# First queries split by VectorE and tokens rounded ahead of the keys in a two-layer cross-attention kernel

**Profile.** One profiled execution on the slowest core, in us unless ns is written; L12 is line 12 of the kernel. 1 busy time (PEld: TensorE's weight loads), 2 busy tenths in 40 slices (PEclk: granted clock), 3 DMA queues, 4 the chain that ended last, 5 costly groups with the idle time before them and its releaser, 6 DMA issues. The chain is left out here.

```text
span 546.0 us, 9862 instructions; the slowest of 8 cores (539.1 to 546.0 us)
## 1 busy us (share of the span) xinstructions
PE 513.6 (94%) x3494; PEld 337.8 (62%) x3494; DVE 379.3 (69%) x1009; ACT 298.1 (55%) x401; POOL 277.9 (51%) x160
## 2 busy tenths in 40 slices
PE   3699999899999999999999999999999999999995
PEld 1488788787676676665489987555455545545321
DVE  0554324447777878762669874999888998988765
ACT  0422222215665656674033324159999889998890
POOL 0311111104898979996510005438769658685731
PEclk9798999999999999999989999999999999999999
DMA  7941128812653545740757644663141341400001
GB/s 206 282 163 58 59 85 194 192 58 76 141 136 81 138 99 121 180 160 4 217 196 195 199 132 60 122 197 40 23 61 16 46 45 16 61 2 0 2 1 38
DMA packets 27550, 56.00 MB, mean 103 GB/s; under 512 B 4877, under 2 KB 16974, under 8 KB 25582
## 3 DMA queue, kind: packets, MB, share of 16 engines
q1 hardware_dynamic: 20302, 47.90, 37.2%
q10 hardware_dynamic: 7200, 7.48, 4.3%
HBM read 36.50 MB, written 7.02 MB: 80 GB/s over the span
## 5 line engine op out<-in xcount | busy, mean ns | idle before, releaser
L1683 DVE CUSTOM_DVE_ANT_0 tile_b<-l_psR,maskN 128x400 f32<-128x400 f32 (+1 forms) x256 | 132.8, 570 | 16.3 <-PE l_psR L1813 15.4
L1593 POOL TENSOR_TENSOR l_pt<-l_pt,l_maskT 128x1024 f32<-128x1024 f32 x45 | 106.3, 2394 | 52.9 <-ACT l_pt L1636 52.9
L873 DVE TENSOR_REDUCE l_acc<-l_psR 128x1 f32<-128x424 f32 (+1 forms) x160 | 87.2, 589 | 21.8 <-PE l_psR L981 21.3
L718 POOL TENSOR_TENSOR l_pair_sums<-l_pt 128x1024 f32<-128x1024 f32 x31 | 73.6, 2381 | 22.5 <-ACT l_pt L810 21.8
L810 ACT ACTIVATE l_pt<-l_psB 128x1024 f32<-128x1024 f32 x64 | 65.4, 1026 | 26.7 <-PE l_psB L1006 11.6
L1651 ACT ACTIVATE l_pt<-l_pt 128x1024 f32<-128x1024 f32 (+1 forms) x76 | 78.2, 1060 | 2.9 <-DVE l_pt L1709 1.4
L1813 PE MATMUL l_psR<-split_w,qst 64*128 64x400 f32 (+1 forms) x256 | 69.2, 410 | 1.0 <-DVE l_acc L1683 0.5
L1813 PEld LDWEIGHTS l_psR<-split_w,qst 64*128 64x128 f32 x256 | 36.4, 183 | 48.2 <-DVE l_acc L1683 35.9
L709 POOL TENSOR_TENSOR l_tok<-hT,l_tok 128x1024 fp32r<-128x1024 f32 (+1 forms) x9 | 18.2, 2024 | 93.5 <-ACT l_tok L786 93.5
L1867 PE MATMUL l_psO<-l_pt,V 128*32 128x512 f32 (+1 forms) x416 | 59.3, 604 | 0.7 <-ACT l_pt L1651 0.4
L969 PE MATMUL l_psB<-l_wvs,l_tok 128*128 128x512 f32 (+1 forms) x204 | 53.5, 418 | 4.5 <-DVE l_wvs L832 4.5
(11 more groups left out here) (164 smaller groups left out, 829.8 us busy)
## 6 DMA issues: line engine op xcount, KB each, us to landing
l_kst<-l_later_keys SPq DMA_DIRECT2D x36, 264.1 KB, 4.3
mid_w<-in_w SPq DMA_DIRECT2D x32, 256.0 KB, 3.5
l_later_keys<-tile_c ACTq DMA_DIRECT2D x21, 256.0 KB, 3.2
split_w<-proj SPq DMA_DIRECT2D x48, 100.1 KB, 4.0
l_kst<-proj SPq DMA_DIRECT2D x12, 264.1 KB, 4.2
l_qst<-proj SPq DMA_DIRECT2D x64, 32.0 KB, 2.0
maskN<-in_maskN SPq DMA_DIRECT2D x2, 800.5 KB, 8.5
hT<-in_ctxT SPq DMA_DIRECT2D x2, 800.0 KB, 17.4
```

Source lines behind the costliest of these rows:

```text
L718: pool.tensor_tensor(pair_sums[:, i, :], pt[:, (full - 1) % NPT0, :], pt[:, full % NPT0, :], ALU.add).then_inc(s_pairs, 1)
L873: dve.tensor_reduce(acc[:, h % 2, qt, c:c + 1], psR[:, ring[at] % NR, 0:w], AX.X, ALU.max).then_inc(s_red, 1)
L1593: pool.tensor_tensor(probabilities(n, r), probabilities(n, r), mask_of(t, r), ALU.add).then_inc(s_padd, 1)
L1683: dve.tensor_tensor_reduce(junk[:, n % 2, 0:hi - lo], bank(at)[:, 0:hi - lo], maskN[:, qt % QT, lo:hi], 1.0, -3e38, ALU.add, ALU.max, acc[ ...
```

**Timings so far.**

| what | us |
|---|---|
| median of 3 runs | 544.93 (544.75 to 545.08) |
| the profiled execution | 547.82 |
| its span, core 0, the slowest | 546.0 |
| spans of the eight cores | 539.1 to 546.0 |
| PE busy, core 0 | 513.6 (94%) |
| DVE, ACT, POOL busy | 379.3, 298.1, 277.9 |

**Task.**

```python
# layer 0, per batch element (x: 512 latents, context: 1601 tokens, width 512, 16 heads)
h = concatenate([context, x], axis=1)
q = x @ q_w + q_b
kv = h @ kv_w + kv_b                      # keys and values, interleaved
attn = softmax(where(mask, q k^T / 32, -inf))
out = rmsnorm(attn v @ out_w + out_b + x) * postnorm_w
y = gelu(out @ mlp_w1 + b1) @ mlp_w2 + b2 + x
# layer 1 (32 query heads, 8 key heads of width 16), keys and values from the context alone
q = y @ Wq + bq ; k = context @ Wk + bk ; v = context @ Wv + bv
attn = softmax(q k^T / sqrt(16) + mask)
result = layernorm(attn v @ Wo + bo + y) * gamma + beta
```

**Modification.** Layer 0: in the hand-written order the tokens' first rounding U(0) goes between K(0,0) and its two parts, so that ACT rounds the tokens before it takes K(0,0) (DVE and POOL have no item that changes places). Behind K(0,0) PE gets three more products of the same operands (six passes) into the bank `psO`, which are not used.

Middle and ramp: the factor 1/4 of the queries moves from their activations to the activation that writes the transposed tokens (`x1T`, L1202). For groups 0 and 1 ACT makes only the high part; the low part is one DVE step straight from the bank (`low_queries`): group 0 after the zeroing of `qst` and before value sum 6, group 1 between value sums 7 and 8. POOL loses both subtractions and keeps the setting to one. A new semaphore `s_qlo` takes their place in the waits of SP and ACT; ACT's wait for an earlier split goes. In the ramp only the factor goes.

```diff
--- before.py
+++ after.py
@@ -290,7 +290,7 @@
 def plan_layer0():
 
     keys = [(k, 0, c) for c in FIRST_CHUNKS[1:] for k in ("K", "Ka", "Kd")] + [(k, 0) for k in ("Q", "Qa", "Qd")]
-    first = [("K", 0, 0), ("Ka", 0, 0), ("Kd", 0, 0), ("U", 0), ("I",)]
+    first = [("K", 0, 0), ("U", 0), ("Ka", 0, 0), ("Kd", 0, 0), ("I",)]
     a = [[(k, h, qt, c) for k in "AT"] for h in (0, 1) for qt in range(QT) for c in range(5)]
     for h in (0, 1):
         a[5 * QT * (h + 1) - 1].append(("N", h))
@@ -948,6 +948,8 @@
                     mm = pe.matmul(psM[:, 0:hi - lo], w[:, weight_slot(g), ko * P:(ko + 1) * P], hT[:, ko, lo:hi],
                                    start=(ko == 0), stop=(ko == KO - 1))
                 mm.then_inc(s_m, 1)
+                for ko in range(3 * (item == ("K", 0, 0))):
+                    pe.matmul(psO[:, 0:hi - lo], w[:, weight_slot(g), ko * P:(ko + 1) * P], hT[:, ko, lo:hi], start=True, stop=True)
 
             elif k == "J":
                 pe.wait_ge(s_wk1, 16)
@@ -1093,7 +1095,7 @@
     s_mn1, s_c1, s_low = (sem("l1_" + n) for n in ("maskN_in", "bc_in", "maskP_bounded"))
     s_mp = [sem(f"l1_maskP_in{i}") for i in range(2)]
     s_k1 = [sem(f"l1_k_in{i}") for i in range(KSLOTS)]
-    s_first, s_place_in = sem("l1_first_q_in0"), sem("l1_place_in")
+    s_first, s_place_in, s_qlo = sem("l1_first_q_in0"), sem("l1_place_in"), sem("mid_queries_split")
     s_w = [sem(f"mid_mlp_w_in{i}") for i in range(NW)]
     s_v, s_vfree, s_s, s_sfree = (sem("mid_" + n) for n in ("v_full", "v_free", "s_full", "s_free"))
     s_pre, s_y, s_ssq, s_rs, s_yn = (sem("mid_" + n) for n in ("pre", "y", "ssq", "rs", "yn"))
@@ -1132,7 +1134,7 @@
         sp.wait_ge(s_split, 4 - EARLY_J)
         copy_keys(sp, kst, k1, 0, s_k1)
         sp.wait_ge(s_zeros, 1)
-        sp.wait_ge(s_split, kq[("Q", 0)])
+        sp.wait_ge(s_qlo, 1)
         copy_first_queries(sp, qst, q1, 0, 0, s_first)
 
     @block.gpsimd
@@ -1147,21 +1149,15 @@
         pool.wait_ge(s_rs, 1)
         pool.tensor_tensor(rs[:, :], rs[:, :], mhalf[:, :], ALU.pow).then_inc(s_rs, 1)
         for item in for_act:
-            if item[0] not in "JQ":
-                continue
-            n = kq[item]
+            n = kq.get(item)
             if item[0] == "J":
                 lo, hi = PR0[item[1]], PR0[item[1] + 1]
                 pool.wait_ge(s_sfree, na[item])
                 pool.tensor_tensor(k1[:, 1, lo:hi], val[:, n % 2, 0:hi - lo], k1[:, 0, lo:hi].bitcast(F32), ALU.subtract).then_inc(s_split, 1)
                 continue
-            if item == ("Q", 0):
-                pool.wait_ge(s_h, NF)
-                for i in range(KSLOTS):
-                    pool.memset(kst[:, i, :].bitcast(F32), 1.0).then_inc(s_ones, 1)
-            high, low = (q1[:, item[1], part, :] for part in (0, 1))
-            pool.wait_ge(s_sfree, na[item])
-            pool.tensor_tensor(low, val[:, n % 2, 0:L], high.bitcast(F32), ALU.subtract).then_inc(s_split, 1)
+        pool.wait_ge(s_h, NF)
+        for i in range(KSLOTS):
+            pool.memset(kst[:, i, :].bitcast(F32), 1.0).then_inc(s_ones, 1)
 
     @block.scalar
     def _(act):
@@ -1178,16 +1174,11 @@
                 mm.then_inc(s_sfree, 1)
 
             elif k == "Q":
-                m = kq[item]
-                if m > 2:
-                    act.wait_ge(s_split, m - 2)
                 act.wait_ge(s_pre, 1)
-                for out in (q1[:, i, 0, :], val[:, m % 2, 0:L]):
-                    mm = act.activation(out, src[:, 0:L], ACT.Identity, bias=bqs[:, i:i + 1], scale=D1 ** -0.5)
-                mm.then_inc(s_sfree, 1)
+                act.activation(q1[:, i, 0, :], src[:, 0:L], ACT.Identity, bias=bqs[:, i:i + 1]).then_inc(s_sfree, 1)
                 if i == 0:
                     act.wait_ge(s_zeros, 1)
-                    act.wait_ge(s_split, m)
+                    act.wait_ge(s_qlo, 1)
                     copy_first_queries(act, qst, q1, 1, 0, s_first)
 
             elif k == "H":
@@ -1200,7 +1191,7 @@
             else:
                 dst = nTs[0] if k == "T" else x1T
                 act.activation(dst[:, :, i * P:(i + 1) * P], src.rearrange("p (k n) -> p k n", k=KO),
-                               ACT.Copy).then_inc(s_sfree, 1)
+                               ACT.Copy, scale=1.0 if k == "T" else D1 ** -0.5).then_inc(s_sfree, 1)
 
     @block.vector
     def _(dve):
@@ -1278,7 +1269,16 @@
         for t in range(EARLY_V, EARLY_V + 2):
             values(t)
         dve.memset(qst[:, :, :].bitcast(F32), 0.0).then_inc(s_zeros, 1)
-        for t in range(EARLY_V + 2, T1 - RAMP_V):
+        def low_queries(g):
+            dve.wait_ge(s_sfree, na[("Q", g)])
+            dve.scalar_tensor_tensor(out=q1[:, g, 1, :], in0=psS[:, na[("Q", g)] % 2, 0:L], scalar=bqs[:, g:g + 1],
+                                     in1=q1[:, g, 0, :].bitcast(F32), op0=ALU.add, op1=ALU.subtract).then_inc(s_qlo, 1)
+
+        low_queries(0)
+        values(EARLY_V + 2)
+        values(EARLY_V + 3)
+        low_queries(1)
+        for t in range(EARLY_V + 4, T1 - RAMP_V):
             values(t)
 
     @block.tensor
@@ -1611,8 +1611,8 @@
                 act.wait_ge(s_ramp, n)
                 if g != RAMP_Q[0]:
                     act.wait_ge(s_q, RAMP_Q.index(g))
-                act.activation(q1[:, g, 0, :], psB[:, n % 4, 0:L], ACT.Identity, bias=keep["bqs"][:, g:g + 1], scale=D1 ** -0.5)
-                act.activation(value, psB[:, n % 4, 0:L], ACT.Identity, bias=keep["bqs"][:, g:g + 1], scale=D1 ** -0.5)\
+                act.activation(q1[:, g, 0, :], psB[:, n % 4, 0:L], ACT.Identity, bias=keep["bqs"][:, g:g + 1])
+                act.activation(value, psB[:, n % 4, 0:L], ACT.Identity, bias=keep["bqs"][:, g:g + 1])\
                    .then_inc(s_ramped, 1)
 
             elif item[0] == "v" and item[2]:
```

**Predicted.** TensorE works back to back in layer 0 except for 4.53 us idle before V(0) on core 0, behind keys, tokens, POOL, DVE. Core gains of 0 to 3.2, taken as 2.0: 544.93 - 2.0 = 542.9 us, range 540.8 to 545.2.

**Outcome.** The kernel needs nearly the same time, 0.3% less.

Over 15 executions each, the kernel before has a median of 545.36 us and the changed one 544.11. Executions in which cores of a die ran at a lower granted clock are left out of all comparisons (three of the changed kernel here, at 559 to 560 us; over all jobs 7 of its 33 and 8 of 92 of the kernel before, which does not settle whether the change makes them more frequent). The ratio is 0.997, 95% interval 0.9957 to 0.9982: 1.6 us faster, between 1.0 and 2.3. The forecast was 2.0 faster, at 542.9. The profiled execution of the changed kernel took 543.02 us.

What follows compares the result with a forecast made beforehand.

Steps and rivals of the forecast that it cites:

- The sum: Whole kernel: gains of 3.2 on core 0 and 0 on core 5, 2.0 us taken for the slowest core; chance 0.55.
- V(0): Layer 0's opening: the first value unit would start at 17.2 us, 2.0 earlier on core 0.
- the second of the two cases: Where weights landed early, POOL is last and V(0) starts about 5.3 us after the tokens' landing.
- first DVE step at 0.7: Sign in the opening: VectorE's first step on the value weights takes 0.7 us instead of 2.26.
- Filler: Three extra products after K(0,0), six passes: 2.2 to 4.2 us, lower end taken, with V(0) and V(1) at full clock.
- The gate: Ahead of K(0,1): it waits for VectorE's step for K(1,0), no earlier than 2.6 us after POOL's end.
- K(0,1) by 27.5 on core 0: Sign in the opening that the prediction is wrong: K(0,1) starts by 27.5 us there; 28.4 was expected.
- Gate takes nearly all: Rival at K(0,1): slowest core hangs on the tokens' landing, some 0.3 us gained, 544.6; chance 0.18.
- Still cold: Rival in the opening: extra products do not hold the clock, core 0 gains 2.0 instead of 3.2, 543.7; chance 0.10.
- All of it: Rival at K(0,1): mask steps precede POOL, the 0.81-clock stretch shrinks too, 4.4 us gained, 540.5; chance 0.08.
- More time at 0.81: Rival: warmer PEs bring a second stretch at 0.81 of the clock, costing 2.8 us, 545.7 to 547.4; chance 0.09.
- The middle: Query low parts moved to VectorE and the factor moved: taken at zero, bounds -0.1 and +0.3 us.

Runs made afterwards that it cites:

- before_again: The kernel before, unchanged, timed and profiled once more: ratio 1.0004 to the kernel before.
- order_only: The kernel before with only the tokens' rounding moved ahead of the keys, without the extra products: ratio 0.9962 to the kernel before.
- gate_off: The changed kernel with VectorE's mask steps one value unit later, behind its step for K(1,0): ratio 0.9933 to the kernel before.
- after_again: The changed kernel, unchanged, run again in the second job: ratio 0.9971 to the kernel before.
- after_third: The changed kernel, unchanged, run again in the third job: ratio 0.9942 to the kernel before.
- opening_only: The kernel before with the change's opening (tokens ahead of keys, three extra products), middle as before: ratio 0.9945 to the kernel before.
- opening_again: The change's opening with the middle as before, run again in the third job: ratio 0.9954 to the kernel before.
- mid_only: The kernel before with only the change's middle and ramp, opening as before: ratio 0.9992 to the kernel before.
- filler_only: The kernel before with only the three extra products after K(0,0), keys still ahead of tokens: ratio 0.9982 to the kernel before.

**Why the prediction came out right, and where its steps were off.**

**The sum.** Forecast 2.0 faster at the slowest core, in a range of 540.8 to 545.2; measured 1.6 (1.0 to 2.3) in the first comparison, 1.6 and 3.2 in its two repeats, by their ratios (0.9971 and 0.9942, of 545). Over the mean of the cores it is 2.1 and 2.8. The size was right, but not every term of it, and in part by luck. The sum took a core that gains nothing, core 5, as the slowest one, and set 2.0 between its 0 and the 3.2 of core 0. Core 5 stood at its gate because the second token chunk was rounded late in that profile (median over cores 22.5 us; 20.2 to 21.5 in the other twelve). In before_again K(0,1) starts 5.8 to 7.2 us after POOL's end on seven of eight cores, far from the gate. The gain at K(0,1) that the sum should have started from is 3.4 at the median (below), and less of it arrives.

**V(0).** "17.2, or 5.3 after the tokens' landing": on cores 1, 2, 4 and 6 it was 5.30 or 5.31 after that landing, 0.7 after POOL's end, and DVE's first step was still held there (0.83 to 1.30 us). So the second of the two cases that the prediction named holds on half of the cores. The sign "first DVE step at 0.7" came on the other four alone. Core 0 was not bound by POOL: V(0) at 15.21 followed the weights' first low part (14.38 + 0.69) and the extra passes. The value weights had landed there by 13.70, well ahead of the 15.6 of the earlier trace rows. The median moved to 15.4, from 17.4 (before) or 18.3 (before_again), against 2.0 forecast for core 0; it follows the landing of the first tokens, which differs between profiles. The 1.28 of the table load fell behind the tokens' landing as forecast (9.42, released by the DMA). The Trainium skill, "ScalarE: Activation LUTs" (What ACT_TABLE_LOAD costs), adds a drain of about 1.38 us: the row shows the next activation at 10.72, 0.02 after the load's end at 10.70, so nothing of it is seen where ACT had been idle.

**Filler.** Six passes took 2.40 on core 0, near the lower end of 2.2 to 4.2 that was chosen. The clock held at 1.00 and V(0), V(1) took 5.69, forecast 5.8. order_only shows that without the filler five of eight cores run V(0) cold.

**The gate.** The mechanism was right on half of the cores, its size off by a little: on core 0 POOL ends at 21.78 + 2.20 = 23.98, and K(0,1) starts 2.36 later at 26.34, not 2.6. The forecast put the held step at the identity's cast; here it is the mask step L848, 3.05 instead of 0.99, which starts 0.01 after POOL's and ends 0.86 after it. In gate_off the same step, without POOL beside it, takes 0.99. I had named K(0,1) by 27.5 on core 0 as a sign that I was wrong. It did start earlier, and for a reason that was an assumption of the sum: the second token chunk is rounded at 20.64 on core 0 here and at 22.51 in the first profile, and the gate moves with it. Nothing shows that the change causes this: the median over cores of that rounding is 22.5 us in the first profile and 20.2 to 21.5 in the other twelve, changed or not. The relation to POOL's end is what could be forecast, not the absolute time.

On cores 1, 3, 5 and 6 of the changed kernel DVE is first, and POOL is held instead. Core 1 (timeline):

```profile
22.45 0.99 DVE L848 TENSOR_SCALAR l_V<-l_V 32x1601 f32<-32x1601 int32 x1 [0.20 <-DMA l_V<-in_mask]
22.61 2.90 POOL L709 TENSOR_TENSOR l_tok<-hT,l_tok 128x1024 fp32r<-128x1024 f32 x1 [7.64 <-ACT l_tok L786]
...
24.02 1.64 DVE L851 TENSOR_SCALAR proj<-l_V,consts 32x256 fp32r<-32x256 f32 x1
```

POOL's 2.20 becomes 2.90, and DVE's later step L851 takes 1.64 where core 2 shows 0.35; K(0,1) comes only 0.7 after POOL's end on these four cores, where the prediction said no earlier than 2.6. Either way DVE and POOL do this work one after the other. The Trainium skill, "SBUF — State Buffer" (Who interferes with whom), describes an exclusive lock on a pair of ports, held for the whole instruction by whichever of DVE and GpSimd comes first; the two rows agree with it.

**What is lost after the gate.** K(0,1) comes 3.8 earlier at the median (30.1 in before_again to 26.35 in after) and the first scores 3.6 (85.2 to 81.6), but the middle begins only 1.8 earlier in that execution (274.7 to 272.9). One pair of profiles exaggerates this. Over all profiles without a stretch at 0.81, the five with the change's opening (after, after_again, after_third, opening_only, opening_again) against the two with the old one (before_again, mid_only), the medians come on average 3.4 earlier at K(0,1), 3.2 at the first scores, 2.8 at the middle's begin and 2.9 at the end. So some 0.5 is lost on the way, which is no more than one profile differs from the next. The prediction said that time given back in the opening arrives at the end "unless another wait eats it first", and looked for such a wait in one core of one profile. One that comes and goes stands at head 5's first scores, near 137 us. Core 2, the slowest of the changed kernel (timeline of PE; issue and landing of the stacked queries that these scores read; a stretch, columns of rows 5):

```profile
134.79 0.35 PE L983 MATMUL l_psR<-l_kst,l_qst 128*128 128x418 f32 x1
137.59 0.69 PE L983 MATMUL l_psR<-l_kst,l_qst 128*128 128x424 f32 x1 [2.45 <-issue]
```

```profile
L651 SPq DMA_DIRECT2D l_qst<-proj x1: 528/528/528, 131.2 to 131.2; - x1
...
DMA to landing us min/median/max: 6.3/6.3/6.3
```

```profile
137.60:141.10 3.50, 3.50 (x21) 1.82 (x21) 1.29 (x6) 1.03 (x1) 0.59 (x1) 0.51 0.80 196
```

The row names "issue", which is no releaser. The DMA's row does: issued at 131.2, 6.3 to land, so 137.5, and PE resumes at 137.59. It then runs 3.5 us at 0.51 of the clock, so such a pause costs up to some 2.4 + 1.7 = 4.1 us (3.5 us at half the clock do the work of 1.8). From first scores to the middle's begin this core takes 193.7 us, and core 5 of the same profile, without a pause, 189.2. On core 3 the same DMA lands after 5.3, at 135.9, PE idles 1.41 and the clock stays. How many cores have a pause over 1.5 us there differs from execution to execution: 4 in after, 3 in after_again, 1 in after_third; 3 in before, 1 in before_again, 2 in mid_only; 0 in both profiles of the opening alone; 1 or 2 in each of the other five. So it costs time in some executions, with and without the change. What sets the landing's luck, and whether starting earlier makes a late landing more frequent, stays open: one profiled execution of each run does not tell it.

**The rivals.** *Gate takes nearly all*: no; the mean gains 2.1 to 2.8. *Still cold*: not with the filler; without it, 2.1 is what is left, as that rival said (2.0). *All of it*: the gate was not passed; gate_off shows what passing it gives, 0.9 at K(0,1). *More time at 0.81*: not seen. Such stretches were in one profile of thirteen, of the kernel before. The Trainium skill, "TensorE: Matmul & The Clock Gate" (Seeing it yourself), ties a clock of 13/16 to three of a die's four cores running dense matmuls; all eight cores do so in all thirteen profiles, so this kernel's runs show that condition met twelve times without such a stretch. The rival had a place in the prediction only because the one profile at hand had it, and so had the reading of core 0's 546.0: I took its distance from the median for luck of unknown place. Two stretches of 2.8 us each at 0.81 are a part of it that I did not count (rows 5 shows one of them), and tokens that landed late on this core (V(0) at 19.2, the median 17.4) may be another, against what I said of its late opening; no run separates them.

**The middle** was taken at 0, with bounds -0.1 and +0.3: measured -0.04 ± 0.19 (mid_only) and 0.01 ± 0.26 (opening_again against after_third), and a cost of 0.25 in the traces. That lies within the bounds by luck, as they stood for late value sums, while the loss is behind the first scores of layer 1, where the sum had put nothing.

**What to carry to other kernels.**

An idle time of TensorE ahead of a dense stretch can cost twice, as itself and as the cold passes behind it: moving work ahead (2.1 us here) and filling the rest with unused passes (1.3 us) pay separately, and the filler pays even where nothing else moves. A gain in an opening is followed to its next gate, here a slow step of VectorE beside GpSimd that stands in front of a bank's release, and that step can be moved behind the release (0.9 us at K(0,1); at the end too little to be shown by itself). A margin of a few tenths of a per cent is compared in one job and over all cores, never between jobs or from one profile of each kernel. A loss smaller than that can still be read from the traces, where the same stretch takes the same time in every profile of a kernel (207.7 against 207.9 to 208.0 us here).

**What the runs showed of the hardware that was not expected.**

- A VectorE step with one input in SBUF, the mask's conversion from integers, is held by GpSimd as the steps with two inputs are: 0.99 us alone, 3.05 beside it. GpSimd is held too when it comes second: 2.20 to 2.90.
- A VectorE step whose first input is in PSUM ran beside GpSimd at its usual 0.63 to 0.69 us.
- Six extra passes kept the granted clock at 1.00 across the gap on seven of eight cores of filler_only; without them it was 0.50 for 3.4 to 6.8 us on most cores (six of eight in before_again). An idle time of 1.9 us at the gate went with a cold stretch again: on core 1 of after_again K(0,1) took 4.65 us instead of 2.96.

```profile
26.55 4.65 PE L948 MATMUL l_psR<-hT,tile_b 128*128 128x400 f32 x8 [1.89 <-DVE tile_c L859]
```

- The same DMA takes 5.3 us to land on one core and 6.3 on another in one execution, which is about what one edit of this study is worth.
